# Gelu of an MLP block written back into its PSUM bank, and split from there

## The chip, the cores and the metric

The kernel runs on one core of one Trainium2 chip, in one launch. The metric is the device time of an execution in microseconds (us). A core has several engines that run side by side, each through its own queue in order: TensorE (PE; its weight loads are a row of their own, PEld), VectorE (DVE), ScalarE (ACT), GpSimd (POOL), and SyncE (SP), which here only issues DMA transfers. They wait for one another by semaphores, which this kernel sets and awaits by hand. SBUF is the large on-chip memory; PSUM is the small one, of eight banks of 128 x 512 fp32 words, into which PE writes.

## The reference, cut to what matters

`x` is 4 batches of 2048 tokens of 256 channels, fp32. A block with modulated layer norms, a long convolution along the tokens, and an MLP:

```
def _L0_attn_ref(x, ...):
    h = _layernorm(x, norm1_w, norm1_b)
    h2 = _s4d(...)                                     # convolution along the tokens
    x = x + h2
    g = _layernorm(x, norm2_w, norm2_b)
    g = gelu(g @ fc1_w.T + fc1_b)                      # 256 -> 1024 channels
    g = g @ fc2_w.T + fc2_b                            # 1024 -> 256 channels
    return x + g

h = _layernorm(x) * (1 + ca) + sa
x = x + ga * _L0_attn_ref(h, ...)
h = _layernorm(x) * (1 + cb) + sb
x = x + gb * tanh(h @ weight @ aux_weight1 @ aux_weight2 + bias)
```

## The kernel before

Tables, modulation, the state pass and the convolution come first (until about 267 us). Then the **main loop** runs over 16 groups of 128 tokens x 4 batches (512 rows). All engines run the same `main(i, par)` for `i` from -1 to 17 by `sweep`, each with its own body; step `i` works on the MLP of group `i`, on the second norm and the last matmul of group `i - 1`, on the tanh, gate and store of group `i - 2`, and on the statistics of group `i + 1`.

fp32 products are made of three fp32r matmuls: each operand is split into a high part (a cast to fp32r) and a low part (the whole less the high part). So a hidden block of 128 channels `m` (of `MB` = 8) goes through four engines:

- `fc1(m)` on PE: 6 matmuls of 128 x 512 into bank `m % 2` of `f1` (a pair of PSUM banks). The first one waits for the bank: it awaits `gelu_done` of block `m - 2`.
- `gelu(m)` on ACT (L653): reads the bank, adds the bias, writes `gel[:, m % 2]` in SBUF, a ring of two.
- `split_hidden(m)` on DVE: a cast of `gel` to `hid_hi` (L920) and a subtraction to `hid_lo` (`low_part`, L896), both into a ring of `HID_RING` = 4 in SBUF. The second counts up `hid_split`.
- `fc2(m)` on PE (L1151): 12 matmuls of 128 x 256 that take `hid_hi` and `hid_lo` as weights and add up in `acc`.

The order on an engine is the order of the code. **PE** in a step: fc1(0), fc1(1), fc1(2), fc1(3), fc2(0), fc1(4), fc2(1), fc1(5), fc2(2), 8 transposes of `zf`, fc1(6), fc2(3), fc1(7), fc2(4), 8 transposes of `zn`, fc2(5), fc2(6), fc2(7), 24 matmuls of the last layer (through the helper of L1004, like fc1).

**DVE** in a step: `s1` and its product with `ga_t` (L946, L948), `tb` from PSUM (L930), split 0, statistics of group `i - 1` (L731, and L721 to L727), split 1, the output sum `tb + xr` (L937), a shift (L892), split 2, statistics of group `i + 1`, split 3, a shift, splits 4 to 7, the splits of `fT` and `gT`. The statistics of group `i - 1` read `xr` after POOL has added `s1` to it (L527).

**ACT**: gelu 0, tanh (L667), gelu 1 to 3, `zf` (L576), gelu 4 and 5, `zn`, gelu 6, `fT`, gelu 7, `fT`, `gT`. **POOL**: `xr` sum (L527), the gate `tb * gb_t` (L534), two small powers (L508), `xr + gab2_t` (L547), which waits for the load of `xr`. **SP** stores `tb` after the output sum, and loads the next `xr` behind that.

Of the kernel before, what the change touches and what calls it, by code (L numbers as in the profile page):

```python
# [23 lines left out]
ACT = mybir.ActivationFunctionType  # L24

P = 128
BANK = 512
# [9 lines left out]
def adaln_block(nc, x, log_tau, log_dt, mix, D, n1w, n1b, n2w, n2b, fc1_w, fc1_b, fc2_w, fc2_b,  # L37
# [6 lines left out]
    MB = HID // P  # L44
# [12 lines left out]
    with ExitStack() as ctx:  # L57
        def tile(stack, name, shape, dt=F32, side="left"):
            return stack.enter_context(nc.sbuf_tensor(name, shape, dt, side=side))
# [14 lines left out]
        fc1b_c = tile(ctx, "fc1b_c", [P, MB])  # L74
# [76 lines left out]
        fT = tile(ctx, "fT", [P, KB, BANK])  # L151
        f_hi = tile(ctx, "f_hi", [P, KB, BANK], F32R)
        f_lo = tile(ctx, "f_lo", [P, KB, BANK], F32R)
        gel = tile(ctx, "gel", [P, 2, BANK])
        hid_hi = tile(ctx, "hid_hi", [P, HID_RING, BANK], F32R)
        hid_lo = tile(ctx, "hid_lo", [P, HID_RING, BANK], F32R)

# [60 lines left out]
        def after(k):  # L218

            return not isinstance(k, int) or k >= 0  # L220
# [331 lines left out]
        def _(act):  # L552
# [95 lines left out]
            def main(i, par):  # L648
                def gelu(m):
                    act.wait_ge(fc1_mm, i * MB + m + 1)  # L650
                    if m >= 2 or after(i - 1):
                        act.wait_ge(hid_split, i * MB + m - 1)
                    act.activation(gel[:, m % 2, :], f1[:, m % 2, :], ACT.Gelu, bias=fc1b_c[:, m:m + 1]).then_inc(gelu_done, 1)  # L653

                def channel_modulated(k, bs=slice(0, B)):

                    for b in range(bs.start, bs.stop):
                        last = act.activation(fT[:, k, b * P:(b + 1) * P], zfT_block(i - 1, k, b), ACT.Identity,
                                              bias=sb_c[:, k, b:b + 1], scale=cb_c[:, k, b:b + 1])
                    last.then_inc(fT_done, 1)  # L660

                if live(i):
                    gelu(0)
                def tanh():
                    for p, bs in pieces(i - 2):
                        act.wait_ge(fb_done, i - 1 + p)
                        act.activation(tb_of(i - 2)[:, bs, :], tb_of(i - 2)[:, bs, :], ACT.Tanh).then_inc(tanh_done, 1)  # L667

                if live(i - 2) and not latest(i):
                    tanh()  # L670
                if live(i):
                    for m in range(1, 4):
                        gelu(m)
                if live(i - 1):
                    for p, bs in pieces(i - 1):
                        act.wait_ge(nmr_done[1], i + p)
                        normed(zf, xr[:, 1 - par, :, :], 1, 1 - par, zf_done, bs)
                if live(i):
                    gelu(4)
                    gelu(5)  # L680
                if live(i + 1):
                    act.wait_ge(nmr_done[0], i + 2)
                    normed(zn, group(h, i + 1), 0, 1 - par, zn_done)
                if live(i):
                    gelu(6)
                if live(i - 1):
                    act.wait_ge(zf_tr, i)
                    if isinstance(i, int) and i == 1:
                        act.wait_ge(mod_columns_in, 16 * 2 * KB)
                if live(i):  # L690
                    if live(i - 1):
                        channel_modulated(0)
                    gelu(7)
                    if live(i - 1):
                        channel_modulated(1)
                elif live(i - 1):
                    for p, bs in pieces(i - 1):
                        act.wait_ge(zf_tr, i + p)
                        channel_modulated(0, bs)
                        channel_modulated(1, bs)  # L700
                    tanh()
                if live(i + 1):
                    act.wait_ge(zn_tr, i + 2)
                    if isinstance(i, int) and i == -1:
                        act.wait_ge(columns_in, 64)
                    for k in range(KB):
                        last = act.activation(gT[:, k, :], tr[:, k, :], ACT.Identity,
                                              bias=n2b_c[:, k:k + 1], scale=n2w_c[:, k:k + 1])
                    last.then_inc(gT_done, 1)
# [4 lines left out]
        def _(v):  # L714
# [180 lines left out]
            def low_part(lo, whole, hi, done):  # L895
                v.tensor_tensor(lo, whole, hi.bitcast(F32), ALU.subtract).then_inc(done, 1)  # L896
# [17 lines left out]
            def main(i, par):  # L914
                def split_hidden(m):
                    ring = m % HID_RING
                    v.wait_ge(gelu_done, i * MB + m + 1)
                    if m >= HID_RING or after(i - 1):
                        v.wait_ge(fc2_mm, i * MB + m + 1 - HID_RING)
                    v.tensor_copy(hid_hi[:, ring, :], gel[:, m % 2, :]).then_inc(hid_hi_done, 1)  # L920
                    v.wait_ge(hid_hi_done, i * MB + m + 1)
                    low_part(hid_lo[:, ring, :], gel[:, m % 2, :], hid_hi[:, ring, :], hid_split)

                def biased():

# [76 lines left out]
        def _(pe):  # L1002
# [129 lines left out]
            def main(i, par):  # L1132
                def fc1(m):
                    if m == 0:
                        pe.wait_ge(g_split, i + 1)
                    if m >= 2 or after(i - 1):
                        pe.wait_ge(gelu_done, i * MB + m - 1)
                    terms = [(w, g, k) for k in range(KB) for w, g in ((fc1_hi, g_hi), (fc1_hi, g_lo), (fc1_lo, g_hi))]
                    for n, (w, g, k) in enumerate(terms):
                        last = mm(f1[:, m % 2, :], w[:, k, m * P:(m + 1) * P], g[:, k, :], n == 0, n == len(terms) - 1)  # L1140
                    last.then_inc(fc1_mm, 1)

                def fc2(m):
                    ring = m % HID_RING
                    pe.wait_ge(hid_split, i * MB + m + 1)
                    if m == 0 and after(i - 1):
                        pe.wait_ge(s1_done, i)
                    for b in range(B):
                        for n, (w, g) in enumerate(((fc2_hi, hid_hi), (fc2_lo, hid_hi), (fc2_hi, hid_lo))):

                            last = pe.matmul(by_batch(acc)[:, b, :], g[:, ring, b * P:(b + 1) * P], w[:, m, :],  # L1151
                                             start=m == 0 and n == 0 and b % 2 == 0, stop=m == MB - 1 and n == 2,
                                             skip_group_check=True)
                    last.then_inc(fc2_mm, 1)

                if live(i):
                    for m in range(6):
                        fc1(m)
                        if m >= FC2_LAG:
                            fc2(m - FC2_LAG)  # L1160
                if live(i - 1):
                    if after(i - 2) and not latest(i):
                        pe.wait_ge(fb_done, i - 1)
                    for p, bs in pieces(i - 1):
                        transposes(lambda k, b: zfT_block(i - 1, k, b), zf, zf_done, i + p, zf_tr, bs)
                if live(i):
                    for m in range(6, MB):
                        fc1(m)
                        fc2(m - FC2_LAG)
                if live(i + 1):  # L1170
                    if after(i):
                        pe.wait_ge(gT_done, i + 1)
                    transposes(lambda k, b: tr[:, k, b * P:(b + 1) * P], zn, zn_done, i + 2, zn_tr)
                if live(i):
                    for m in range(MB - FC2_LAG, MB):
                        fc2(m)
                if live(i - 1):

                    if latest(i):
                        pe.wait_ge(fb_done, i - 1)  # L1180
                    for p, bs in pieces(i - 1):
                        pe.wait_ge(f_split, i + p)
                        for b in range(bs.start, bs.stop):
                            terms = [(g, w, k) for k in range(KB) for g, w in ((f_hi, wf_hi), (f_hi, wf_lo), (f_lo, wf_hi))]
                            for n, (g, w, k) in enumerate(terms):
                                last = mm(by_batch(fo)[:, b, :], g[:, k, b * P:(b + 1) * P], w[:, k, :], n == 0, n == len(terms) - 1)
                        last.then_inc(f_mm, 1)
# [31 lines left out]
```

## Time and profile before

| | |
|---|---|
| three executions | 726.21, 726.94, 729.24 us; median 726.94 |
| span of the profiled execution | 726.1 us |
| PE busy | 621.3 us, 86% of the span |
| DVE, ACT, POOL busy | 581.7 (80%), 333.6 (46%), 309.1 us (43%) |
| mean granted clock of TensorE | 0.913 of full speed |

The page gives for the profiled execution its span, from the first to the last instruction; it is 0.8 us under the median. Busy time counts an engine's instructions, not its waits. Matmuls are pipelined: the time of a matmul in a row is longer than the distance to the next one, so a rate is read from one start to the next. A row of the timeline gives start, duration, engine, line, operation, and in square brackets the idle time ahead of it with what ended it.

### The profile page before, as it was taken

Reading aid. Unit: us, or ns where it says so; the run is one execution under the profiler, and the core shown is the slowest. Engines: PE = TensorE matmul, PEld = TensorE weight load, DVE = VectorE, ACT = ScalarE, POOL = GpSimd, SP = SyncE. Lnnn points to the kernel's source line nnn. Section 1 sums busy time; section 2 is a strip of 40 time slices with the busy share of each in tenths; the row PEclk is TensorE's granted clock in tenths of the full one; section 3 lists DMA queues with packets and bytes.
Section 4 is the critical chain, followed back from the end, with each engine's and each line's share of the span. In section 5 each row is a group of like instructions: output and inputs, shape, how many; then the busy total and the mean of one; then the engine's idle time right before and its main releaser. Section 6 shows DMA issues by size and latency. Waiting matters only on the chain.

```text
span 726.1 us, 12220 instructions
## 1 busy us (share of the span) xinstructions
PE 621.3 (86%) x4331; PEld 546.2 (75%) x4331; DVE 581.7 (80%) x1085; ACT 333.6 (46%) x618; POOL 309.1 (43%) x185
## 2 busy tenths in 40 slices
PE   4565555757799849999999999999999999999984
PEld 0453444545688848898998998999999999999973
DVE  3689999999534336789899899889889889889864
ACT  0746555556001023356456346346346446456423
POOL 3456666663245631125324334334334334334333
PEclk9567887687989968999999999999999999999996
DMA  7639930000356420001011011011011011012101
GB/s 214 178 92 248 253 76 0 0 0 0 79 143 161 130 74 1 1 1 59 6 53 58 16 42 58 20 38 58 24 34 58 27 31 58 29 30 59 31 28 59
DMA packets 58167, 45.81 MB, mean 63 GB/s; under 512 B 24205, under 2 KB 55570, under 8 KB 58138
## 3 DMA queue, kind: packets, MB, share of 16 engines
q1 hardware_dynamic: 56778, 45.41, 22.2%
q8 instruction: 19, 0.31, 0.2%
q10 hardware_dynamic: 1360, 0.01, 0.1%
q14 instruction: 10, 0.08, 0.0%
HBM read 32.79 MB, written 12.61 MB: 63 GB/s over the span
## 4 chain that ended last, share of the span: by engine, by line
PE 66%; DVE 18%; DMA 6%; issue 5%; POOL 2%; ACT 1%; DVEq 1%; SPq 1%; ACTq 0%; POOLq 0%
PE ps L1004 36%; PE ps L1151 25%; DVE bn L731 6%; PE ps L1129 4%; DMA toep<-toep_d 3%; DVE nmr L765 3%; DVE mv L721 2%; DMA h<-in_L_attn_x_dram 1%; DVE h L761 1%; DVE ym L771 1%; DMA mod_d<-modr 1%; POOL rstd L493 1%; DMA sa_t<-mod_d 1%; DVEq L731 1%; DVE mv L725 0%
## 5 line engine op out<-in xcount | busy, mean ns | idle before, releaser
L653 ACT ACTIVATE gel<-ps,fc1b_c 128x512 f32<-128x512 f32 x128 | 87.7, 686 | 194.9 <-PE ps L1004 127.0
L1151 PE MATMUL ps<-fc_hi,hid_hi 128*128 128x256 f32 x512 | 145.5, 284 | 0.2
L1151 PE MATMUL ps<-fc_lo,hid_hi 128*128 128x256 f32 x512 | 144.2, 282 | 0.0
L1151 PE MATMUL ps<-fc_hi,hid_lo 128*128 128x256 f32 x512 | 143.2, 280 | 0.0
L527 POOL TENSOR_TENSOR xr<-s,xr 128x1024 f32<-128x1024 f32 (+1 forms) x17 | 38.7, 2276 | 171.5 <-DVE s L948 171.5
L1004 PE MATMUL ps<-g_hi,fc_hi 128*128 128x512 f32 x256 | 103.3, 404 | 3.5 <-DVE g_lo L896 3.5
L920 DVE CAST hid_hi<-gel 128x512 fp32r<-128x512 f32 x128 | 81.8, 639 | 27.5 <-ACT gel L653 27.0
L1004 PE MATMUL ps<-g_hi,fc_lo 128*128 128x512 f32 x256 | 101.5, 396 | 0.0
L1004 PE MATMUL ps<-g_lo,fc_hi 128*128 128x512 f32 x256 | 101.4, 396 | 0.0
L1151 PEld LDWEIGHTS ps<-fc_hi,hid_hi 128*128 128x128 f32 x512 | 96.3, 188 | 4.6 <-DVE hid_lo L896 1.1
L1151 PEld LDWEIGHTS ps<-fc_lo,hid_hi 128*128 128x128 f32 x512 | 96.3, 188 | 3.4
L1151 PEld LDWEIGHTS ps<-fc_hi,hid_lo 128*128 128x128 f32 x512 | 96.6, 189 | 0.0
L896 DVE TENSOR_TENSOR hid_lo<-gel,hid_hi 128x512 fp32r<-128x512 f32 x128 | 92.9, 726 | 4.4
L1004 PE MATMUL ps<-ym,e_y 128*128 128x256 f32 x128 | 50.1, 559 | 46.1 <-DVE ym L771 46.1
L1004 PEld LDWEIGHTS ps<-ym,e_y 128*128 128x128 f32 x128 | 33.7, 275 | 58.8 <-DVE ym L771 30.8
L508 POOL TENSOR_TENSOR rstd<-ve,mhalf 128x4 f32<-128x4 f32 (+1 forms) x33 | 38.8, 1175 | 91.0 <-DVE ve L727 91.0
L731 DVE BATCH_NORM_STATS2 bn<-h 128x6 f32 (+1 forms) x192 | 65.9, 408 | 10.3 <-POOL h L499 5.3
L1004 PE MATMUL ps<-zh,toep 64*64 64x64 f32 x1024 | 59.6, 285 | 8.4 <-DMA toep<-toep_d 8.4
L1004 PEld LDWEIGHTS ps<-zh,toep 64*64 64x64 f32 x1024 | 56.5, 157 | 11.3 <-issue 6.5
L576 ACT ACTIVATE z<-h,nmr,rstd 128x256 f32 (+1 forms) x64 | 33.2, 589 | 58.8 <-DVE nmr L765 58.7
L518 POOL TENSOR_TENSOR h<-h,p_tab 128x512 f32<-128x512 f32 (+2 forms) x33 | 40.3, 1225 | 45.6 <-DVE h L908 45.6
L1004 PEld LDWEIGHTS ps<-g_hi,fc_hi 128*128 128x128 f32 x256 | 48.6, 190 | 11.8 <-DVE g_lo L896 3.9
(134 smaller groups left out, 1261.2 us busy)
## 6 DMA issues: line engine op xcount, KB each, us to landing
h<-in_L_attn_x_dram SPq DMA_DIRECT2D x16, 512.0 KB, 5.7
toep<-toep_d SPq DMA_DIRECT2D x32, 256.0 KB, 4.1
xr<-in_L_attn_x_dram SPq DMA_DIRECT2D x16, 512.0 KB, 4.4
out_dram<-tb SPq DMA_DIRECT2D x15, 512.0 KB, 3.2
toep_d<-kpad SPq DMA_DIRECT2D x2, 2048.0 KB, 12.2
w_raw<-in_L_attn_fc_w_dram SPq DMA_DIRECT2D x8, 256.0 KB, 4.1
wm<-in_L_wmod_dram SPq DMA_DIRECT2D x1, 1024.0 KB, 8.3
wm<-in_L_wmod_dram SPq DMA_DIRECT2D x1, 512.0 KB, 4.0
```

The source lines that it names most:

```text
L508: pool.tensor_tensor(rstd[:, par, which, bs], ve[:, which, bs], mhalf[:, which, bs], ALU.pow) \
L518: pool.tensor_tensor(hc, hc, pc, ALU.add).then_inc(p_added, 1)
L527: pool.tensor_tensor(xr[:, 1 - par, bs, :], s1[:, bs, :], xr[:, 1 - par, bs, :], ALU.add).then_inc(x2_done, 1)
L576: last = act.activation(out_of[:, b, :], in_of[:, b, :], ACT.Identity, bias=nmr[:, par, which, b:b + 1], scale=rstd[:, par, which, b:b + 1])
L653: act.activation(gel[:, m % 2, :], f1[:, m % 2, :], ACT.Gelu, bias=fc1b_c[:, m:m + 1]).then_inc(gelu_done, 1)
L731: last = v.bn_stats(bn[:, which, b, :], src[:, b, :])
L765: v.scalar_tensor_tensor(nmr[:, par, kinds(t), :], mv[:, 0, kinds(t), :], -0.5, rstd[:, par, kinds(t), :], ALU.mult, ALU.mult).then_inc(nm ...
L896: v.tensor_tensor(lo, whole, hi.bitcast(F32), ALU.subtract).then_inc(done, 1)
L920: v.tensor_copy(hid_hi[:, ring, :], gel[:, m % 2, :]).then_inc(hid_hi_done, 1)
L1004: return pe.matmul(o, lhs, rhs, start=start, stop=stop)
L1129: last = pe.transpose(dst(k, b), src[:, b, k * P:(k + 1) * P], ident[:, :])
L1151: last = pe.matmul(by_batch(acc)[:, b, :], g[:, ring, b * P:(b + 1) * P], w[:, m, :], start=m == 0 and n == 0 and b % 2 == 0, stop=m == MB ...
```

## The change

The gelu writes its result back into the bank that it read. DVE takes the high and the low part from that bank. The ring `gel` goes away, and with it ACT's wait for `hid_split`. Since the bank holds the result of gelu until it is split, `fc1(m)` awaits `hid_split` of block `m - 2` where it awaited `gelu_done`. No instruction changes its place on its engine; only operands and waits differ.

```diff
-        gel = tile(ctx, "gel", [P, 2, BANK])
...
                 def gelu(m):
                     act.wait_ge(fc1_mm, i * MB + m + 1)
-                    if m >= 2 or after(i - 1):
-                        act.wait_ge(hid_split, i * MB + m - 1)
-                    act.activation(gel[:, m % 2, :], f1[:, m % 2, :], ACT.Gelu, bias=fc1b_c[:, m:m + 1]).then_inc(gelu_done, 1)
+                    act.activation(f1[:, m % 2, :], f1[:, m % 2, :], ACT.Gelu, bias=fc1b_c[:, m:m + 1]).then_inc(gelu_done, 1)
...
-                    v.tensor_copy(hid_hi[:, ring, :], gel[:, m % 2, :]).then_inc(hid_hi_done, 1)
+                    v.tensor_copy(hid_hi[:, ring, :], f1[:, m % 2, :]).then_inc(hid_hi_done, 1)
                     v.wait_ge(hid_hi_done, i * MB + m + 1)
-                    low_part(hid_lo[:, ring, :], gel[:, m % 2, :], hid_hi[:, ring, :], hid_split)
+                    low_part(hid_lo[:, ring, :], f1[:, m % 2, :], hid_hi[:, ring, :], hid_split)
...
                     if m >= 2 or after(i - 1):
-                        pe.wait_ge(gelu_done, i * MB + m - 1)
+                        pe.wait_ge(hid_split, i * MB + m - 1)
```

## Rows read from the trace of the kernel before

**Rows 1.** Page, part 1: busy us, share of the span, instructions.
```profile
PE 621.3 (86%) x4331; PEld 546.2 (75%) x4331; DVE 581.7 (80%) x1085; ACT 333.6 (46%) x618; POOL 309.1 (43%) x185
```

**Rows 2.** Page, part 2: busy tenths and granted clock in 40 slices.
```profile
PE   4565555757799849999999999999999999999984
...
PEclk9567887687989968999999999999999999999996
```

**Rows 3.** Page, part 4: shares of the chain that ended last.
```profile
PE 66%; DVE 18%; DMA 6%; issue 5%; POOL 2%; ACT 1%; DVEq 1%; SPq 1%; ACTq 0%; POOLq 0%
```

**Rows 4.** Waits of PE from 270 us on: us in total, times, longest.
```profile
PE ps L1129 <- ACT zf L576: 5.1, 1, 5.1
PE ps L1004 <- DVE g_lo L896: 3.5, 1, 3.5
PE ps L1004 <- DVE f_lo L896: 2.0, 1, 2.0
```

**Rows 5.** Timeline of PE, one step: first matmuls of fc1(0), (2), (3), (4), (5); next fc1(0).
```profile
515.36 0.39 PE L1004 MATMUL ps<-g_hi,fc_hi 128*128 128x512 f32 x1
...
518.16 0.39 PE L1004 MATMUL ps<-g_hi,fc_hi 128*128 128x512 f32 x1
...
519.56 0.39 PE L1004 MATMUL ps<-g_hi,fc_hi 128*128 128x512 f32 x1
...
522.38 0.40 PE L1004 MATMUL ps<-g_hi,fc_hi 128*128 128x512 f32 x1
...
525.19 0.40 PE L1004 MATMUL ps<-g_hi,fc_hi 128*128 128x512 f32 x1
...
542.50 0.39 PE L1004 MATMUL ps<-g_hi,fc_hi 128*128 128x512 f32 x1
```

**Rows 6.** Timeline of ACT, same step: gelu of blocks 0 and 3.
```profile
517.04 0.69 ACT L653 ACTIVATE gel<-ps,fc1b_c 128x512 f32<-128x512 f32 x1 [7.15 <-PE ps L1004]
...
523.11 0.69 ACT L653 ACTIVATE gel<-ps,fc1b_c 128x512 f32<-128x512 f32 x1 [2.66 <-DVE hid_lo L896]
```

**Rows 7.** Timeline of DVE, same step: splits 0, 1, 3, 5 and what stands between.
```profile
517.85 0.43 DVE L920 CAST hid_hi<-gel 128x512 fp32r<-128x512 f32 x1 [0.99 <-ACT gel L653]
...
518.92 1.40 DVE L731 BATCH_NORM_STATS2 bn<-xr 128x6 f32<-128x256 f32 x4
520.36 0.94 DVE L721 TENSOR_TENSOR mv<-bn 128x4 f32<-128x4 f32 x1
...
521.86 0.43 DVE L920 CAST hid_hi<-gel 128x512 fp32r<-128x512 f32 x1
...
522.93 1.22 DVE L937 TENSOR_TENSOR tb<-tb,xr 128x1024 f32<-128x1024 f32 x1
...
525.20 1.40 DVE L731 BATCH_NORM_STATS2 bn<-h 128x6 f32 x4
...
527.36 0.43 DVE L920 CAST hid_hi<-gel 128x512 fp32r<-128x512 f32 x1
...
529.91 2.63 DVE L920 CAST hid_hi<-gel 128x512 fp32r<-128x512 f32 x1
```

**Rows 8.** Timeline of POOL, same step: the gate, and the sum into the loaded `xr`.
```profile
518.75 2.52 POOL L534 TENSOR_TENSOR tb<-tb,gb_t 128x1024 f32<-128x1024 f32 x1 [0.92 <-ACT tb L667]
...
529.38 2.88 POOL L547 TENSOR_TENSOR xr<-xr,gab_t 128x1024 f32<-128x1024 f32 x1 [0.74 <-DMA xr<-in_L_attn_x_dram]
```

**Rows 9.** DVE groups by form, 370 to 726 us: count | busy us, mean ns | idle before.
```profile
L946 DVE TENSOR_TENSOR s<-ps,h 128x1024 f32<-128x1024 f32 x12 | 14.7, 1225 | 7.6 <-PE ps L1151 7.6
L948 DVE TENSOR_TENSOR s<-s,ga_t 128x1024 f32<-128x1024 f32 x12 | 14.7, 1225 | 0.4
...
L930 DVE TENSOR_TENSOR zn<-ps,fb_t 128x512 f32<-128x512 f32 x2 | 1.4, 689 | 0.2 <-PE ps L1004 0.2
```

**Rows 10.** Timeline of PE in the state pass: three groups of eight like matmuls.
```profile
90.21 1.99 PE L1004 MATMUL ps<-ym,e_y 128*128 128x256 f32 x8 [3.73 <-DVE ym L771]
...
99.59 3.78 PE L1004 MATMUL ps<-ym,e_y 128*128 128x256 f32 x8 [4.26 <-DVE ym L771]
...
108.88 3.67 PE L1004 MATMUL ps<-ym,e_y 128*128 128x256 f32 x8 [2.68 <-DVE ym L771]
```

**Rows 11.** Stretches there: length; PE, PEld, DVE, ACT, POOL busy; granted clock; DMA, GB/s.
```profile
90.00:92.00 2.00, 1.79 (x8) 1.44 (x8) 2.00 (x7) 2.00 (x5) 0.69 (x1) 1.00 0.97 236
...
110.00:112.00 2.00, 2.00 (x6) 1.55 (x5) 1.97 (x6) 1.98 (x5) 2.00 (x1) 0.50 0.00 0
```

## Prediction before the run

> **What bounds the kernel now.** I read the page from the top, then the main loop alone, then one step of it. PE is busy for 621.3 of 726.1 us [rows 1], and the slices show where: from the fifteenth of 40 on it stands at 8 or 9 tenths, and from the sixteenth to the last but one the granted clock is full [rows 2]. PE also has 66% of the chain that ended last [rows 3]. The list of PE's waits after 270 us has three entries of one time each, 10.6 us in all [rows 4]; they lie at the start of the loop and in its tail. So between them PE never stands still, and the loop lasts as long as its matmuls.
>
> One step of the loop goes from one fc1(0) to the next, 515.36 to 542.50, or 27.14 us [rows 5]. Its blocks follow without a gap: fc1(2) to fc1(3) takes 1.40 us, so fc2(0) begins at 519.56 + 1.40 = 520.96, and as fc1(4) begins at 522.38 a block of fc2 takes 1.42.
>
> Now the place that the change touches. PE begins fc1(3) at 519.56 [rows 5], while DVE begins split 1 only at 521.86 [rows 7]: PE runs ahead of DVE here by more than two blocks. It may, because the bank is free as soon as ACT has read it. ACT pays for DVE instead: gelu 3 comes at 523.11 after 2.66 us of idle that ended with DVE's `hid_lo` [rows 6]. ACT has the time, PE has not. Split 1 is late because the statistics of group i - 1 (from 518.92) stand ahead of it on DVE.
>
> **The change part by part.** Four parts, costed in the step that begins at 515.36.
>
> *The gelu into PSUM.* No row has ACT writing into PSUM. The nearest is the gelu itself, 0.69 us [rows 6]. I take that. A few tenths either way touch only split 0 and fc1(2), and PE waits after fc1(2) anyway (below); DVE has slack there too, as L721 takes 0.94 us, until 521.30, right behind the end of POOL's gate at 518.75 + 2.52 = 521.27 [rows 7, 8]. So it costs nothing until split 0 is over 0.6 us late; beyond that every tenth moves fc1(3) by a tenth.
>
> *The split out of PSUM.* The low part reads one PSUM and one SBUF operand where it read two from SBUF; the same pair of kinds at 128x1024 takes 1225 ns either way (L946, L948) [rows 9], so nothing. The cast takes 0.43 us from SBUF when it is alone [rows 7]. No row has a cast of this size from PSUM. Its bounds are 0.43 us, and 0.95 us as much above the value I take as 0.43 is below; that value is the 0.69 us of the addition of 128x512 out of PSUM [rows 9]. A split then takes 0.26 more: 1.07 (517.85 to 518.92) becomes 1.33, 2.1 us more DVE time a step. On the other side, the cast of split 5 took 2.63 us while POOL summed into `xr`, 529.38 to 532.26 [rows 7, 8]; if a cast from PSUM doesn't wait for POOL, 2.2 us come back. So DVE's load stays where it is, and what counts is the order.
>
> The Trainium skill, "VectorE: DVE Perf Modes", section "Why PSUM operands drop a tier", says that an operand in PSUM caps an fp32 operation at one element a cycle, which speaks against this change. Worked out by that rule the cast is an estimated 0.69 us, as taken above, and without it 0.43 us; the step would be 0.7 us shorter by the latter.
>
> *ACT's wait for `hid_split`.* It goes, but ACT is then held by PE, which waits for the same split. Worth nothing.
>
> *PE's new wait.* fc1(2) waits for split 0, fc1(3) for split 1, and so on; queued behind fc1(3) are fc2(0) and all of the step. I take 0.1 us from DVE's last word to PE, as gelu 0 ends at 517.04 + 0.69 = 517.73 and DVE starts at 517.85 [rows 6, 7].
> - Split 0: cast from 517.85, low part from 518.57, done 519.26. fc1(2) starts at 519.36 instead of 518.16: 1.2 us late, ends 520.76.
> - Statistics start at 519.18 instead of 518.92; L721 still ends at 521.30 with POOL's gate. So split 1 stays at 521.86: low part from 522.58, done 523.27. fc1(3) starts at 523.37 instead of 519.56: **3.81 us late**. PE is idle from 520.76 to 523.37, 2.6 us.
> - fc2(0) runs from 524.77, fc1(4) from 526.19. DVE: output sum from 523.19, split 2 from 524.40, done 525.81: in time.
> - Statistics of group i + 1 from 525.73, 2.16 us as before (525.20 to 527.36), split 3 from 527.89, done 529.30. fc2(1) ends at 529.00, so fc1(5) waits until 529.40 instead of 525.19: **4.21 us late**, 0.4 more.
> - From here PE has its 2 blocks of fc2 and the transposes between the fc1: split 4 ends near 530.8, and fc1(6) comes at 533.0. Splits 5 to 7 are each ahead of PE by over a microsecond. Nothing more is lost, and nothing gained back: the next step begins 4.21 late.
>
> So a step takes 27.14 + 4.21 = 31.35 us at full clock. I count 15 steps (groups 1 to 15), 63 us. The first step has no statistics ahead of split 1 and loses only the 1.2 us at fc1(2), say 1. Sum: **64 us**, from a span of 726.1 to 790.
>
> *The clock.* Between fc1(1)'s end at 518.16 and 523.37 PE would work for 1.4 of 5.2 us. The state pass shows what idle time does: eight like matmuls took 1.99 us after 3.73 us of idle, but 3.78 and 3.67 after 4.26 and 2.68 [rows 10]; the granted clock is 1.00 (2.4 GHz) in a stretch of the first group, 0.50 (1.2 GHz) in one of the last [rows 11]. So a gap of this size makes the clock fall sometimes, and a fall costs some 1.7 us of PE (3.67 less 1.99). Of that 0.4 disappears in the wait of fc1(5): 1.3 net. I take half of the 15 steps, 8 x 1.3 = **10 us**.
>
> **The rivals.**
> - *A, the forecast:* waits of 4.2 us a step, and a fall in some steps: 726.1 + 64 + 10 = 800 of span, 801 beside the median (0.8 above the profiled span). Its own range is 792 to 810 (a fall in 1 to 15 steps).
> - *B, no fall, or a cheap cast:* the clock stays up as it did after 3.73 us [rows 10]: 791. If the cast also keeps its 0.43 us, split 1 ends 0.26 earlier and split 3 no longer holds fc1(5): 3.55 a step, 726.9 + 15 x 3.55 + 1 = 781.
> - *C, the clock falls in nearly every step, or stays down longer.* For it speaks that after 4.26 and 2.68 us it did [rows 10]. Fifteen falls of 1.7 us, none absorbed, and a cast of 0.95 us (split 1 and 3 later, 5.0 a step): 726.9 + 75 + 1 + 25 = 828.
> The Trainium skill, "TensorE: Matmul & The Clock Gate", section "HAM oscillation — how this bites in real kernels", tells of a kernel whose TensorE waits in every tile and starts every tile at the low clock. By that rule this is case C, 810 with the cast taken here; rows 10 bear it out in two of three.
> - *D, not slower.* Place: DVE's queue ahead of split 1. If DVE, no longer held by POOL (2.2 us at split 5), came to the statistics so early that split 1 ended by 519.5, PE would find every bank free. The price would then be nothing, 724 to 728, as PE has next to no idle time to win [rows 4]. Against it: the statistics need POOL's `xr` sum, this needs `s1`, and `s1` needs PE's own fc2(7), so time won at split 5 doesn't reach split 1; split 1 would have to come 3.8 us earlier. That the waits cost nothing because they overlap others is the same case: PE has no other.
>
> **How the numbers follow.** A 56%, B 22%, C 18%, D 2%; 2% for something slower still. Predicted 801. The range goes from 779 (B with the cheap cast, a little below) to 823 (most of C), which leaves out about 2 in 10 of the unknown sizes. A measurement of this kernel tells about 0.5% (3.6 us) from no change: faster 1%, same 1%, slower 98%.
>
> **What would show it.** In the profile after: PE waits for `hid_lo` (L896) twice or three times a step, the longest near 2.6 us ahead of fc1(3); a step of about 31 to 33 us; ACT's waits for `hid_lo` gone; the cast from PSUM at 0.69 with no long one beside POOL's sum; slices in the loop with a granted clock under 1. I would be wrong if PE shows no wait for `hid_lo`, or if split 1 starts much before 521.86 less 515.36 = 6.5 us after fc1(0): the longest wait is worked out from that one number. A cast far from 0.69 would show in the second wait, at fc1(5).

## The result, and the profile after

The changed kernel takes 795.91 us (median of four executions, 793.38 to 798.21), beside 727.34 us for the kernel before in the same session: a ratio of 1.0939, with a 95% interval of 1.0907 to 1.0971. It is 68.6 us slower. The prediction said 801, with a range of 779 to 823.

Lines after the removed ones stand lower, most of them by three: L1004 is now L1001, L1151 is L1148, L896 is L893, L920 is L917, L653 is L650, L721 is L718; the transposes of L1129 are L1126, and `zf` of L576 is L575. In the experiments the numbers differ again by a few; the names of the tiles stay. The page of the changed kernel, parts 1, 2 and 4:

```profile
span 793.8 us, 12094 instructions
...
PE 637.2 (80%) x4331; PEld 550.0 (69%) x4331; DVE 580.3 (73%) x1085; ACT 333.9 (42%) x618; POOL 295.5 (37%) x185
...
PE   4666555668898497898988988989889889898893
...
PE 56%; DVE 26%; issue 6%; DMA 4%; ACT 4%; POOL 2%; DVEq 1%; SPq 1%; ACTq 0%; POOLq 0%
```

DVE has the same busy time as before (580.3 and 581.7 us), but its share of the chain that ended last went from 18 to 26% [rows 3], and PE's from 66 to 56%. In the loop PE's slices, a closed row of nines before [rows 2], now alternate. What PE waits for, from 270 us on (us in total, times, longest):

```profile
PE ps L1001 <- DVE hid_lo L893: 48.8, 32, 3.0
PE ps L1126 <- ACT zf L575: 5.1, 1, 5.1
PE ps L1001 <- DVE g_lo L893: 3.5, 1, 3.5
PE ps L1001 <- DVE f_lo L893: 1.9, 1, 1.9
```

The last three were there before [rows 4]. The first is new: 32 waits in 16 steps, 48.8 us (the start of fc1(5), 0.3 us late behind fc2(1), is not in the list). One step on PE, the first matmuls of fc1(0), (2), (3), (4), (5) and of the next fc1(0), as in [rows 5]:

```profile
552.05 0.39 PE L1001 MATMUL ps<-g_hi,fc_hi 128*128 128x512 f32 x1
...
555.90 0.50 PE L1001 MATMUL ps<-g_hi,fc_hi 128*128 128x512 f32 x1 [0.89 <-DVE hid_lo L893]
...
559.80 0.50 PE L1001 MATMUL ps<-g_hi,fc_hi 128*128 128x512 f32 x1 [2.25 <-DVE hid_lo L893]
...
562.71 0.39 PE L1001 MATMUL ps<-g_hi,fc_hi 128*128 128x512 f32 x1
...
565.81 0.50 PE L1001 MATMUL ps<-g_hi,fc_hi 128*128 128x512 f32 x1
...
583.25 0.39 PE L1001 MATMUL ps<-g_hi,fc_hi 128*128 128x512 f32 x1
```

fc1(2) begins 3.85 us after fc1(0), where it was 2.80; fc1(3) 7.75 after, where it was 4.20; fc1(5) 13.76, where it was 9.83. The step takes 31.2 us for 27.14. DVE in that step, as in [rows 7]: splits 0, 1 and 3, and the statistics:

```profile
554.43 0.69 DVE L917 CAST hid_hi<-ps 128x512 fp32r<-128x512 f32 x1 [0.89 <-ACT ps L650]
...
555.76 1.40 DVE L728 BATCH_NORM_STATS2 bn<-xr 128x6 f32<-128x256 f32 x4
557.19 0.57 DVE L718 TENSOR_TENSOR mv<-bn 128x4 f32<-128x4 f32 x1
...
558.33 0.69 DVE L917 CAST hid_hi<-ps 128x512 fp32r<-128x512 f32 x1
559.05 0.69 DVE L893 TENSOR_TENSOR hid_lo<-ps,hid_hi 128x512 fp32r<-128x512 f32 x1
...
564.34 0.69 DVE L917 CAST hid_hi<-ps 128x512 fp32r<-128x512 f32 x1
```

Split 1 still starts right behind the statistics, 6.28 us after fc1(0); its low part ends at 559.74, and PE starts at 559.80. In that step ACT's gelu 3 waits for PE; it waited for DVE before [rows 6]:

```profile
561.50 0.66 ACT L650 ACTIVATE ps<-ps,fc1b_c 128x512 f32<-128x512 f32 x1 [3.24 <-PE ps L1001]
```

The prices of the two changed operations, 290 to 760 us (count, busy us, mean ns): the cast from PSUM, and the gelu into PSUM.

```profile
L917 DVE CAST hid_hi<-ps 128x512 fp32r<-128x512 f32 x120 | 82.8, 690 | 88.9 <-ACT ps L650 88.6
```
```profile
L650 ACT ACTIVATE ps<-ps,fc1b_c 128x512 f32<-128x512 f32 x120 | 79.3, 661 | 254.0 <-PE ps L1001 254.0
```

Last, the clock. Stretches of two steps, around the wait for split 1 and behind it (the granted clock is the third number from the end):

```profile
556.00:560.00 4.00, 1.75 (x7) 1.15 (x8) 3.84 (x12) 0.66 (x1) 2.76 (x2) 1.00 0.00 0
524.00:528.00 4.00, 1.76 (x7) 1.19 (x6) 3.84 (x11) 0.66 (x1) 2.46 (x2) 0.93 0.00 0
528.00:532.00 4.00, 4.00 (x19) 3.42 (x19) 3.86 (x13) 1.53 (x3) 0.00 (x0) 0.64 0.55 159
```

In the step at 552 the clock stays at full speed (2.4 GHz) through the gap; in the one ahead of it, it falls to half (1.2 GHz) near the end of the gap and stays there until about 531, while fc1(3) and the first matmuls of fc2(0) run. Of the 13 steps behind the first two, seven take 31.0 to 31.2 us and six, each with one such fall, take 32.2 to 32.3. Six is the number of the traced execution. The four executions take 793.38, 795.52, 796.31 and 798.21 us at a mean granted clock of 0.915, 0.912, 0.903 and 0.899, so the others may have had fewer or more; no trace of them shows it.

So the 67.7 us by which the span grew go to these places, from the starts of fc1(0) in both traces: 13 steps at full clock, 52.4 (4.03 each); six falls of the clock, 6.8 (1.14 each); the first two steps, 1.5 and 3.95; from the last fc1(0) to the end, 3.5; and 0.55 less ahead of the loop.

### The profile page after: what moved, and what is told of

Its sections match the earlier page's. It is cut to its first block, busy times and chain, and to the rows that moved or that the text cites. A ratio compares the mean times of both kernels' runs of the same rounds, so it can differ in the third digit from the quotient of the medians.

```text
span 793.8 us, 12094 instructions
## 1 busy us (share of the span) xinstructions
PE 637.2 (80%) x4331; PEld 550.0 (69%) x4331; DVE 580.3 (73%) x1085; ACT 333.9 (42%) x618; POOL 295.5 (37%) x185
## 4 chain that ended last, share of the span: by engine, by line
PE 56%; DVE 26%; issue 6%; DMA 4%; ACT 4%; POOL 2%; DVEq 1%; SPq 1%; ACTq 0%; POOLq 0%
PE ps L1001 31%; PE ps L1148 21%; DVE bn L728 7%; DVE hid_hi L917 4%; PE ps L1126 4%; DVE hid_lo L893 3%; ACT ps L650 2%; DVE nmr L762 2%; DVE mv L718 2%; DMA toep<-toep_d 2%; DMA h<-in_L_attn_x_dram 1%; DVE h L758 1%; DVE tb L934 1%; DVE ym L768 1%; DMA mod_d<-modr 1%
## 5 line engine op out<-in xcount | busy, mean ns | idle before, releaser
L650 ACT ACTIVATE ps<-ps,fc1b_c 128x512 f32<-128x512 f32 x128 | 84.6, 661 | 269.3 <-PE ps L1001 269.3
L917 DVE CAST hid_hi<-ps 128x512 fp32r<-128x512 f32 x128 | 88.3, 690 | 97.3 <-ACT ps L650 96.9
L1001 PE MATMUL ps<-g_hi,fc_hi 128*128 128x512 f32 x256 | 109.1, 426 | 53.1 <-DVE hid_lo L893 48.8
L1148 PE MATMUL ps<-fc_hi,hid_hi 128*128 128x256 f32 x512 | 147.6, 288 | 0.0
L1148 PE MATMUL ps<-fc_lo,hid_hi 128*128 128x256 f32 x512 | 146.5, 286 | 0.0
L1148 PE MATMUL ps<-fc_hi,hid_lo 128*128 128x256 f32 x512 | 145.4, 284 | 0.0
L1001 PE MATMUL ps<-g_hi,fc_lo 128*128 128x512 f32 x256 | 103.0, 402 | 0.0
L1001 PE MATMUL ps<-g_lo,fc_hi 128*128 128x512 f32 x256 | 102.8, 402 | 0.0
L1001 PEld LDWEIGHTS ps<-g_hi,fc_hi 128*128 128x128 f32 x256 | 49.6, 194 | 75.6 <-DVE hid_lo L893 65.1
L1148 PEld LDWEIGHTS ps<-fc_hi,hid_hi 128*128 128x128 f32 x512 | 98.8, 193 | 3.8
L1148 PEld LDWEIGHTS ps<-fc_lo,hid_hi 128*128 128x128 f32 x512 | 98.8, 193 | 3.6
L1148 PEld LDWEIGHTS ps<-fc_hi,hid_lo 128*128 128x128 f32 x512 | 99.1, 194 | 0.0
L893 DVE TENSOR_TENSOR hid_lo<-ps,hid_hi 128x512 fp32r<-128x512 f32 x128 | 88.5, 692 | 4.4
L1001 PE MATMUL ps<-ym,e_y 128*128 128x256 f32 x128 | 47.6, 536 | 46.3 <-DVE ym L768 46.3
L1001 PEld LDWEIGHTS ps<-ym,e_y 128*128 128x128 f32 x128 | 32.5, 265 | 58.3 <-DVE ym L768 34.3
L507 POOL TENSOR_TENSOR rstd<-ve,mhalf 128x4 f32<-128x4 f32 (+1 forms) x33 | 32.8, 993 | 101.4 <-DVE ve L724 101.4
L1001 PE MATMUL ps<-zh,toep 64*64 64x64 f32 x1024 | 59.5, 284 | 8.1 <-DMA toep<-toep_d 7.8
L1001 PEld LDWEIGHTS ps<-zh,toep 64*64 64x64 f32 x1024 | 56.3, 157 | 11.1 <-issue 7.7
L575 ACT ACTIVATE z<-h,nmr,rstd 128x256 f32 (+1 forms) x64 | 33.2, 589 | 58.8 <-DVE nmr L762 58.8
L1001 PEld LDWEIGHTS ps<-g_hi,fc_lo 128*128 128x128 f32 x256 | 49.1, 192 | 12.0
```

Source lines behind the costliest of these rows:

```text
L507: pool.tensor_tensor(rstd[:, par, which, bs], ve[:, which, bs], mhalf[:, which, bs], ALU.pow) \
L575: last = act.activation(out_of[:, b, :], in_of[:, b, :], ACT.Identity, bias=nmr[:, par, which, b:b + 1], scale=rstd[:, par, which, b:b + 1])
L650: act.activation(f1[:, m % 2, :], f1[:, m % 2, :], ACT.Gelu, bias=fc1b_c[:, m:m + 1]).then_inc(gelu_done, 1)
L917: v.tensor_copy(hid_hi[:, ring, :], f1[:, m % 2, :]).then_inc(hid_hi_done, 1)
L1001: return pe.matmul(o, lhs, rhs, start=start, stop=stop)
```

## The experiments

The theory (Q): PE waits in DVE's queue, since a bank is now busy until its block is split, and there are two banks. The rival (P): the operands in PSUM cost the time. Ratios are to the kernel before, timed beside each.

**The wait alone.** The kernel before, with `gel` in SBUF, and only PE's wait changed:

```diff
                     if m >= 2 or after(i - 1):
-                        pe.wait_ge(gelu_done, i * MB + m - 1)
+                        pe.wait_ge(hid_split, i * MB + m - 1)
```

> The kernel before with one line of the change alone: fc1(m) awaits hid_split of block m - 2; gelu and split still go through gel in SBUF. Theory Q (PE waits in DVE's queue): the wait makes nearly all of the loss. Cast 0.43 us, so split 0 ends 0.26 us earlier than in the changed kernel and split 1 too: fc1(3) about 3.6 us late per step, fc1(5) no later than that, a step of 30.7 to 30.9 us at full clock; 727 + 15 x 3.6 + 1 = 782, and with a fall of the clock of 1.1 to 1.7 us in some 6 steps 789 to 792. Rival P (operands in PSUM cost the time): 727 to 735.

Measured: 782.76 us, 1.0782 [1.0764, 1.0800]. Steps of 30.71 to 30.74 us (the last one 30.45), 3.6 more than before. The waits of PE in one of them, at fc1(2) and fc1(3):

```profile
546.85 0.50 PE L1004 MATMUL ps<-g_hi,fc_hi 128*128 128x512 f32 x1 [0.73 <-DVE hid_lo L896]
550.83 0.50 PE L1004 MATMUL ps<-g_hi,fc_hi 128*128 128x512 f32 x1 [2.33 <-DVE hid_lo L896]
```

So one line of the diff makes 56 of the 69 us, with gelu's result and both operands of the split still in SBUF; rival P falls. Without a fall of the clock 782 had been expected, and in the trace the clock doesn't fall once, although the gaps are as long as in the changed kernel. The operands make the rest: 0.45 us a step (31.16 less 30.71), most of it at fc1(5), which had no wait here, and the falls that came with it.

**Split 1 ahead of the statistics.** The changed kernel with:

```diff
                 if live(i):
                     split_hidden(0)
+                    split_hidden(1)
                 if live(i - 1):
                     for p, bs in pieces(i - 1):
                         v.wait_ge(x2_done, i + p)
                         statistics(xr[:, 1 - par, :, :], 1, i + p, bs)
-                if live(i):
-                    split_hidden(1)
```

> The changed kernel, with split 1 moved ahead of the statistics of group i - 1 on DVE. Theory Q: PE's longest wait (2.3 us at fc1(3)) goes, as split 1 is then done 5.3 us after fc1(0) starts, when fc1(2) ends; but split 2 and split 3 stay behind the same two statistics and the output sum, so the wait comes back at fc1(4) (about 2.1 us) and fc1(5) (about 0.6). A step stays at 31.0 to 31.4 us: 790 to 797. Rival S (it is the place of split 1 alone): 1.2 us a step are left of 4.05, so 745 to 750.

Measured: 806.59 us, 1.1107 [1.1057, 1.1158]: no gain, as theory Q had it, but 10 us above its range. The wait at fc1(3) is gone and comes back at fc1(4), 2.62 us where 2.1 was expected:

```profile
562.81 0.50 PE L1000 MATMUL ps<-g_hi,fc_hi 128*128 128x512 f32 x1 [0.89 <-DVE hid_lo L893]
570.04 0.50 PE L1000 MATMUL ps<-g_hi,fc_hi 128*128 128x512 f32 x1 [2.62 <-DVE hid_lo L893]
```

The timelines of DVE and of POOL show the part that I had left out: DVE's shift ahead of split 2 waits 0.91 us for POOL's power, which took 1.93 us beside DVE's output sum (566.26 to 567.48), where it otherwise takes 1.01. So a step takes 31.98 us at full clock, where 31.0 to 31.4 was expected. Besides, the clock falls in eight of the 13 steps behind the first two, which then take 32.6 to 34.1 us.

```profile
568.38 0.16 DVE L889 SCALAR_TENSOR_TENSOR nmr<-mv,rstd 128x4 f32<-128x4 f32 x1 [0.91 <-POOL rstd L507]
568.57 0.69 DVE L917 CAST hid_hi<-ps 128x512 fp32r<-128x512 f32 x1
```
```profile
566.42 1.93 POOL L507 TENSOR_TENSOR rstd<-ve,mhalf 128x4 f32<-128x4 f32 x1 [1.76 <-DVE ve L724]
572.12 1.01 POOL L507 TENSOR_TENSOR rstd<-ve,mhalf 128x4 f32<-128x4 f32 x1 [3.77 <-DVE ve L724]
```

**Four splits ahead.** The changed kernel with DVE's order rearranged further: splits 0 to 2, statistics of group i - 1, split 3, shift, output sum (these two were the other way round), split 4, statistics of group i + 1, split 5, shift, splits 6 and 7.

```diff
                 if live(i):
-                    split_hidden(0)
+                    for m in range(3):
+                        split_hidden(m)
...
-                    split_hidden(1)
+                    split_hidden(3)
...
-                    split_hidden(2)
+                    split_hidden(4)
...
-                    split_hidden(3)
+                    split_hidden(5)
...
-                    for m in range(4, 8):
+                    for m in range(6, 8):
                         split_hidden(m)
```

> The changed kernel, with DVE's queue reordered: splits 0 to 2 first, then statistics of group i - 1, split 3, shift, output sum, split 4, statistics of group i + 1, split 5, shift, splits 6 and 7. Same instructions, same operands in PSUM, same waits. Theory Q: what is left is the way through two banks at the start of a step (fc1(0), gelu, split, then fc1(2): 1.2 us) and 0.5 us at fc1(5): about 1.7 us a step, 750 to 757, the clock at full speed nearly throughout. Rival P (operands in PSUM): no change, 790 to 797.

Measured: 797.53 us, 1.0985 [1.0966, 1.1003]: a miss, by 40 us, and just where rival P would have it. But the step is another one. PE's waits in it, behind the one at fc1(2): at fc1(6), fc1(7) and the transposes of `zn` (and 0.28 us at the last layer).

```profile
537.03 0.50 PE L1002 MATMUL ps<-g_hi,fc_hi 128*128 128x512 f32 x1 [0.22 <-DVE hid_lo L893]
540.51 0.51 PE L1002 MATMUL ps<-g_hi,fc_hi 128*128 128x512 f32 x1 [0.40 <-DVE hid_lo L893]
544.76 1.09 PE L1127 MATMUL ps<-ident,zn 128*128 128x128 f32 x8 [1.17 <-ACT zn L575]
```

The timeline of ACT says why. `zf`, the normalized `xr`, waits for the shift on DVE, which now comes later, and gelu 4 stands behind `zf` in ACT's queue. That gelu starts at 534.90, 3 us after its matmuls ended (the last begins at 531.27), and runs on into gelu 5:

```profile
532.91 2.08 ACT L575 ACTIVATE zf<-xr,nmr,rstd 128x256 f32<-128x256 f32 x4 [3.36 <-DVE nmr L889]
534.90 1.20 ACT L650 ACTIVATE ps<-ps,fc1b_c 128x512 f32<-128x512 f32 x2
```

Later the second shift on DVE takes 2.12 us for 0.15, as POOL's sum into `xr` (540.09 to 542.47) got ahead of it, and `zn` with gelu 6 behind it waits for that:

```profile
540.37 2.12 DVE L889 SCALAR_TENSOR_TENSOR nmr<-mv,rstd 128x4 f32<-128x4 f32 x1
```
```profile
540.09 2.38 POOL L546 TENSOR_TENSOR xr<-xr,gab_t 128x1024 f32<-128x1024 f32 x1
```

So the wait seemed to have gone from one queue into another: new theory Q2, to be tested against R, that DVE's work is the bound in whatever order.

**ACT's queue too.** The kernel with four splits ahead, and two more moves: on ACT gelu 4 goes ahead of `zf` and gelu 6 ahead of `zn`; POOL's sum into `xr` waits for the second shift.

```diff
-                    for m in range(1, 4):
+                    for m in range(1, 5):
                         gelu(m)
...
-                    gelu(4)
                     gelu(5)
+                    gelu(6)
...
-                if live(i):
-                    gelu(6)
...
+                if live(i + 1):
+                    pool.wait_ge(nmr_done[0], i + 2)
```

> The kernel with four splits first, and two more changes of order: on ACT gelu 4 stands ahead of zf and gelu 6 ahead of zn, and POOL's sum into the loaded xr waits for the second shift on DVE, so that it no longer holds it. Theory Q2 (the wait moved from DVE's queue into ACT's: there gelu 4 stood behind zf, which waits for the statistics that were moved back, and gelu 6 behind zn): zf and zn no longer hold gelu 4 and 6, splits 4 and 6 come in time, PE waits for hid_lo at fc1(2) and fc1(3) alone, some 1.5 us a step: 28.6 us, 748 to 755. Rival R (the sum of the work of DVE from split 0 to split 5 is the bound whatever the order): 790 or more.

Measured: 750.37 us, 1.0304 [1.0281, 1.0326], steps of 28.7 us (28.6 expected). All of PE's waits between 290 and 730 us:

```profile
PE ps L1002 <- DVE hid_lo L893: 13.4, 15, 1.1
```

Some 46 of the 69 us come back with the same instructions, the same operands in PSUM and the same two banks, by order and one wait of POOL. One wait a step is left in the list, at fc1(2): the way of block 0 through fc1, gelu and split. It makes fc1(2) 1.05 us late; the rest of the 1.6 us a step are delays of under 0.2 us each at fc1(3) to fc1(6). R falls.

**Four banks, and three.** The changed kernel with a ring of four PSUM banks for fc1. The gelu and the split use `f4` in the same way. `zn` is transposed into `fo` instead of `tr`, one fc2 block later; the last lines stand ahead of the last layer.

```diff
+        f4 = ps[:, 2:6, :]
...
-                        last = mm(f1[:, m % 2, :], w[:, k, m * P:(m + 1) * P], g[:, k, :], n == 0, n == len(terms) - 1)
+                        last = mm(f4[:, m % 4, :], w[:, k, m * P:(m + 1) * P], g[:, k, :], n == 0, n == len(terms) - 1)
...
-                    if m >= 2 or after(i - 1):
-                        pe.wait_ge(hid_split, i * MB + m - 1)
+                    if m >= 4 or after(i - 1):
+                        pe.wait_ge(hid_split, i * MB + m - 3)
...
+                if live(i):
+                    fc2(MB - FC2_LAG)
                 if live(i + 1):
                     if after(i):
                         pe.wait_ge(gT_done, i + 1)
-                    transposes(lambda k, b: tr[:, k, b * P:(b + 1) * P], zn, zn_done, i + 2, zn_tr)
+                    if live(i - 1):
+                        pe.wait_ge(fT_done, KB * i)
+                    transposes(lambda k, b: fo[:, k, b * P:(b + 1) * P], zn, zn_done, i + 2, zn_tr)
...
+                    if live(i + 1):
+                        pe.wait_ge(gT_done, i + 2)
```

> The changed kernel with a ring of four PSUM banks for fc1 (f1 and tr) instead of two: fc1(m) awaits hid_split of block m - 4. The transposes of zn go to fo, which is free between the reads of zf and the last matmul; they come one fc2 block later on PE. Gelu in place and both splits out of PSUM as in the changed kernel. Theory Q: with two more blocks of way PE finds each bank free; no wait of PE for hid_lo in full steps, a step of 27.1 to 27.3 us, 725 to 731. Rival P (reading and writing PSUM from ACT and DVE slows PE or DVE): 780 or more. If the freed DVE were worth something, it would be under 725; I expect not, as PE is full.

Measured: 728.74 us, 1.0029 [1.0018, 1.0040]. Steps of 27.14 us, one hundredth more than before. PE's waits from 290 us on have none for `hid_lo`; the first of the list are those of the tail:

```profile
PE ps L1127 <- ACT zf L576: 5.1, 1, 5.1
PE ps L1002 <- DVE f_lo L894: 1.9, 1, 1.9
```

So gelu in place and splits out of PSUM cost PE nothing when the ring is deep enough, and gain nothing either. Of the 2.1 us over the kernel before, the span shows 0.6, in the first two steps (25.61 and 28.06 for 25.17 and 27.87). The traced execution of the kernel before has a span of 726.1 us, and the twelve timed beside this run have 723.8 to 725.7; where the rest lies stays open.

The same with a ring of three (`f4[:, m % 3, :]`):

```diff
-                    if m >= 4 or after(i - 1):
-                        pe.wait_ge(hid_split, i * MB + m - 3)
+                    if m >= 3 or after(i - 1):
+                        pe.wait_ge(hid_split, i * MB + (m - 2 if m >= 3 else (-1, 0, -2)[m]))
```

> The kernel with four banks, with a ring of three instead: fc1(m) awaits hid_split of block m - 3 (within a step; the first three of a step await the blocks of the step before that had their bank). Theory Q: fc1(3) finds split 0 done 3.7 us after fc1(0) starts, in time for 4.2; fc1(4) needs split 1, done at 7.7, where PE is there at 7.0: one wait of 0.8 us a step, with the first weight load behind it 0.9; a step of 28.0, 738 to 742. If the loss went by the number of banks in another way (each bank less costs the same), it would be about 760.

Measured: 741.15 us, 1.0181 [1.0161, 1.0201], steps of 28.00 us. One wait a step, at fc1(4) as expected, of 0.6 us for 0.8:

```profile
PE ps L1002 <- DVE hid_lo L894: 9.3, 15, 1.2
```

Two, three and four banks give 31.2, 28.0 and 27.1 us a step: the first bank more is worth 3.2, the second 0.9. The kernels with three and four banks also have the moved transposes; a ring of two with them was not run, but they stand behind fc1(7) and so behind all of these waits in the step.

**The gap filled.** The changed kernel with eight matmuls more on PE, whose result no one reads:

```diff
                     last.then_inc(fc1_mm, 1)
+                    if m == 2:
+                        for n in range(8):
+                            mm(acc[:, 0, :], fc1_hi[:, 0, 0:P], g_hi[:, 0, :], True, True)
```

> The changed kernel with eight matmuls of 128x512 more on PE behind fc1(2), into acc, which fc2(0) starts anew later: 1.9 us of work that no one needs, in the 2.5 us gap ahead of fc1(3). All waits stay. Theory K (the clock falls because of that gap): no half clock in the loop, every full step 31.2 us where 6 of 15 were 32.3; span 787, time 788 to 790. Rival L (the falls have another cause, or the extra work delays fc1(3)): 795 or more.

Measured: 789.79 us, 1.0849 [1.0825, 1.0874]. All 13 steps behind the first two take 31.0 to 31.2 us, and the granted clock is full throughout them. PE's waits between 290 and 730 us:

```profile
PE ps L1001 <- DVE hid_lo L893: 18.6, 28, 1.2
```

More work on PE, and 6 us less. The steps are as long as those steps of the changed kernel that have no fall, so the falls there come with the gap, and the 6 us are their price. That such a gap is not enough for a fall is shown by the kernel with the wait alone.

## Why the prediction was right, and where it was off

*PE has no slack, and the new wait stands in DVE's queue.* Right, shown by the wait alone (56 of 69 us). The three places were named with 1.20, 3.81 and 4.21 us of lateness at fc1(2), fc1(3) and fc1(5); they came with 1.05, 3.55 and 3.93, and the wait at fc1(3), put at 2.6 us, is 2.25. Nothing was gained back behind them, as said: fc1(6) is 4.04 us late.

*The sizes.* The step was said to be 31.35 us at full clock and is 31.2. Two small terms had been missed, of opposite sign. L718 ends earlier than L721 did [rows 7], as POOL's gate begins 0.08 us sooner in the step and takes 2.38 us instead of 2.52 [rows 8]: split 1 starts 0.22 us sooner. And each first matmul behind a wait takes 0.1 us more until the next one (555.90 to 556.70 for three of them, where three took 0.70). The first step loses 1.5 us for "say 1". All waits together cost 61 us for 64.

*The cast.* 690 ns where 0.69 us had been taken; the one beside POOL's sum is no longer long. DVE's busy time stayed where it was, as the two sides (2.1 and 2.2 us a step) said it would.

*The gelu.* 661 ns for 685 before, on slack. Its wait for DVE is gone and its idle time is all for PE, as said; no run removes that wait alone.

*The clock.* The mechanism, falls that come with the gap and are in part taken up at fc1(5), was right; the term was mis-sized: 8 falls of 1.3 us were taken, 10 us in all; there were six of 1.14 in the traced execution, 6.8 us. In the step ahead of the one shown, the fall makes fc1(4) 1.5 us later than in the step at 552, and 0.4 of it is taken up by fc1(6), most at the wait of fc1(5). That the number came near is in part luck: half of the steps was a choice from three groups of matmuls [rows 10], and the kernel with the wait alone has the same gap and no fall. The span forecast as 800 is 793.8: 3 us less for the falls, 3 for the waits. The sign that was to show it in the slices of the page doesn't: a fall of a few us in a slice of 20 leaves the digit at 9; it takes short stretches. The Trainium skill, "TensorE: Matmul & The Clock Gate", section "HAM oscillation — how this bites in real kernels", has a kernel that starts every tile at the low clock. Here it was six steps of thirteen, and none in the kernel with the wait alone, so the measurement stands between that rule and no fall at all.

*Rivals B and C.* B's sum with a cheap cast, 781, is in effect the kernel with the wait alone, whose casts stay at their price from SBUF: 782.76. C had every step fall, none of it taken up, and a cast of 0.95 us; none of the three came.

*Rival D* (not slower) was held off by the argument that the time won at split 5 doesn't reach split 1. That held: the long cast is gone, and split 1 starts 0.22 us sooner in the step, not 3.8. The order runs show that this place could be helped by moving work in three queues; cheaper casts alone, as in the kernel with the wait alone, left 56 us.

## What to carry to other kernels

A buffer that is handed on in place is held until its last reader is done, so its ring has to cover the whole way through the engines, and not the first step of it. Before such a change, read at which time the new last reader is done, in the trace, against the time at which the producer comes back for the buffer; what stands in the reader's queue ahead of it counts in full. When an order in one queue is changed, follow what was moved back into the next engine's queue, too.

## What the runs showed of the hardware beyond that

- DVE and POOL hold each other up in both directions. POOL's sum into the loaded `xr` took 2757 ns on average before and 2400 after, its power 1215 and 1012; it goes with the source of the casts, as with the wait alone (casts from SBUF) it is 2664 and 1222, and with four banks (from PSUM) 2408 and 1012. And a shift of 0.15 us on DVE took 2.12 beside POOL's sum. The Trainium skill, "SBUF — State Buffer", section "🔬 SBUF: two separate sides", has the two engines share a pair of ports as an exclusive lock, for DVE's fast modes and for two operands in SBUF. The traces agree: the cast from SBUF took 2.63 us beside POOL's sum [rows 7, 8], and out of PSUM casts and differences take 0.69 beside POOL (with four splits ahead, the cast at 523.96 lies inside POOL's sum of `s1` and `xr`, 522.96 to 525.35).
- A gap of PE of the same 2.2 to 2.3 us let the clock fall in six of 13 steps of one kernel and in none of another; a gap of 2.6 (split 1 ahead) in eight of 13. Where the longest wait of a step was 1.2 us or less (four splits ahead, ACT's queue too, three banks, the gap filled), it fell in none. What decides it beyond the gap was not tried.
